# Two-layer graph attention: reordered transposes, gate quarters on VectorE, reordered preparation

## What was changed

In the loop (gate of group j by seven products, group i in layer 0): SyncE issues the transposes of the next group's state before the load of x1 and before the transposes of the probabilities. Each gate quarter is read from its accumulator by VectorE, with the bias added in the first of its products; the four copies by ScalarE and the two bias additions by GpSimd are gone. The second half of K is read before the normalisation of the second tile of layer 1's output. ScalarE recomputes the kept state ahead of the normalisation, GpSimd adds one output bias later, and the scale of the next group's rows comes between two parts of the output. In the preparation, the gate weights' quarters are stored later, with waits to match, and their terms are made earlier.

```diff
 # SyncE
+                    if seven_gate(j):
+                        after_held(sp, transposes_held, v_psum, 2 * i + 2)
+                        transpose_rows(0, 0, ht0_hi, i + 1)
+                        transpose_rows(0, 1, ht0_lo, i + 1)
                     after_alone(sp, eye_made, full_made[1], 2 * j + 2)
                     after_alone(sp, eye_made, x1_moved, DMA * (2 * j + 2))
                     sp.dma_start(x1, x_g[i]).then_inc(x1_moved, DMA)
...
-                if nxt:
+                if nxt and not (mid and seven_gate(j)):
                     after_held(sp, transposes_held, v_psum, 2 * i + 2)
                     transpose_rows(0, 0, ht0_hi, i + 1)
                     transpose_rows(0, 1, ht0_lo, i + 1)
...
                 elif third:
+                    store_gate_quarters()
                     gate_residents()
 # VectorE
-                def add_gate(n):
-                    t, half = ((0, 0), (1, 1), (1, 0))[n]
-                    dve.wait_ge(g_psum, g_before(j) + 4 + n)
-                    dve.wait_ge(gate_copied, 4 * (j - 2) + 1 + n)
-                    nc.vector.scalar_tensor_tensor(gate[:, t, columns(half)], gate_place(3 + n), col(w_undo, WG),
-                                                   gate[:, t, columns(half)], ALU.mult, ALU.add)\
-                        .then_inc(gate_summed, 1)
+                def gate_quarter(form):
+                    t, half, made = {0: (0, 0, 0), 1: (1, 1, 0), 2: (1, 0, 0), 3: (0, 0, 1), 4: (1, 1, 2),
+                                     6: (0, 1, 0), 5: (1, 0, 3)}[form]
+                    dve.wait_ge(g_psum, g_before(j) + form + 1)
+                    if made:
+                        dve.wait_ge(g_ready, g_before(j) + made)
+                    else:
+                        dve.wait_ge(y_ready, 2 * p + 2)
+                    nc.vector.scalar_tensor_tensor(gate[:, t, columns(half)], gate_place(form), col(w_undo, WG),
+                                                   gate[:, t, columns(half)] if made else bg_row[:, columns(half)],
+                                                   ALU.mult, ALU.add).then_inc(g_ready, 1)
...
+                if last and not (mid and seven_gate(j)):
                     output_first(1, p)
                 if now:
                     dve.wait_ge(k_psum, 2 * i + 2)
                     biased_columns(1, pair_prj[1], kt, bk_col, col(w_undo, WK), k_ready)
+                if last and mid and seven_gate(j):
+                    output_first(1, p)
...
                     h_low(0)
                     h_source(0)
                     h_target(0)
+                    gate_quarter(0)
                     h_low(1)
+                    gate_quarter(1)
                     h_source(1)
+                    gate_quarter(2)
                     h_target(1)
                     split_source_and_target()
-                    add_gate(0)
+                    gate_quarter(3)
                     context_low(0)
-                    add_gate(1)
+                    gate_quarter(4)
...
-                    add_gate(2)
+                    gate_quarter(6)
+                    gate_quarter(5)
 # ScalarE
+                if last and seven_gate(j):
+                    h_from_kept(0, p)
                 if mid:
                     act.wait_ge(shift_ready[1], j + 1)
...
                 if last and seven_gate(j):
-                    h_from_kept(0, p)
...
-                if mid and seven_gate(j):
-                    copy_gate(0)
-                    copy_gate(1)
-                    copy_gate(2)
...
-                    if seven_gate(j):
-                        copy_gate(3)
 # GpSimd
-                    if seven_gate(j):
-                        add_gate_bias(0)
-                        add_gate_bias(1)
```

More of the change, by code:

```diff
@@ L551, in build_two_layer_gnn @@
         state_landed = sem("state_landed")
-        gate_copied = sem("gate_copied")
-        gate_summed = sem("gate_summed")
         block = ctx.enter_context(nc.Block())
@@ L596, in build_two_layer_gnn @@
         HIGH_STORED, FIRST_LOW_STORED, TERMS_STORED, ALL_STORED = 3 * DMA, 5 * DMA, 8 * DMA, 16 * DMA
-        GATE_HIGH_STORED, GATE_STORED = 27 * DMA, 32 * DMA
+        GATE_HIGH_STORED, GATE_TERMS_STORED, GATE_STORED = 19 * DMA, 24 * DMA, 32 * DMA
         CLOSED = 2 * DMA * (2 + 3 * (GROUPS - 4)) + 16 * DMA
@@ L699, in first_forms @@
                 def first_forms():
-                    sp.wait_ge(forms_stored, GATE_STORED)
+                    sp.wait_ge(forms_stored, GATE_TERMS_STORED)
                     for n, form in ((1, B11), (2, B21), (3, T3), (0, T2)):
@@ L704, in gate_forms @@
                 def gate_forms():
+                    sp.wait_ge(forms_stored, GATE_STORED)
                     for n, form in enumerate((B11, T3, T2, B21)):
@@ L835, in one @@
                 elif third:
-                    store_gate_quarters()
                     store_gate_highs()
@@ L981, in project_h @@
                         if t:
-                            pe.wait_ge(g_ready, 2 * p + 2)
+                            pe.wait_ge(g_ready, g_before(p) + 2)
                     else:
@@ L1070, in logit_operands @@
                     else:
-                        pe.wait_ge(g_ready, 2 * j + 1)
+                        pe.wait_ge(g_ready, g_before(j) + 1)
                     for t in range(T):
@@ L1157, in gate_form @@
                     elif n == 2:
-                        pe.wait_ge(gate_copied, 4 * s + 1)
+                        pe.wait_ge(g_ready, g_before(j) + 1)
                     elif n == 3:
@@ L1162, in gate_form @@
                         pe.wait_ge(weight_loaded[WF][0], 5 * DMA)
-                        pe.wait_ge(gate_copied, 4 * s + 3)
+                        pe.wait_ge(g_ready, g_before(j) + 3)
                     elif n == 6:
-                        pe.wait_ge(gate_summed, 3 * s + 2)
+                        pe.wait_ge(g_ready, g_before(j) + 5)
                     if n < 4:
@@ L1190, in form_product @@
                         pe.wait_ge(ct_ready, 2 * g + 1)
[L1191 to L1194, removed]
+                        pe.wait_ge(g_ready, g_before(g - 1) + 4 if seven_gate(g - 1) else g_before(g - 1) + 2)
                     elif n == 1:
                         if seven_gate(g - 1):
-                            pe.wait_ge(gate_copied, 4 * (g - 3) + 4)
+                            pe.wait_ge(g_ready, g_before(g - 1) + 6)
                         else:
@@ L1202, in form_product @@
                         if seven_gate(g - 1):
-                            pe.wait_ge(gate_summed, 3 * (g - 3) + 3)
+                            pe.wait_ge(g_ready, g_before(g - 1) + 7)
                         else:
@@ L1242, in project_output @@
                     elif mid:
-                        pe.wait_ge(g_ready, 2 * j + 2)
+                        pe.wait_ge(g_ready, g_before(j) + 2)
                     else:
@@ L1605, in scaled_scores @@
                     if isinstance(i, int) and i == 2:
-                        dve.wait_ge(forms_stored, GATE_STORED)
+                        dve.wait_ge(forms_stored, GATE_TERMS_STORED)
                     elif mid and seven_gate(j):
@@ L1717, in low_gate_term @@
                     dve.wait_ge(weight_hi, made_high(GATE_TERM, form))
-                    dve.wait_ge(terms_summed, 8)
+                    dve.wait_ge(terms_summed, 7 if form in (T1, T3) else 8)
                     nc.vector.scalar_tensor_tensor(gate_t_low[form], gate_term_of[form], col(w_scale, WG),
@@ L2012, in one @@
                     variance(0, rows, i + 1)
+                if isinstance(i, int) and i == 2:
+                    for form in (T1, T3, T2):
+                        low_gate_term(form)
                 if last:
-                    output_last(1, p)
+                    output_elu(1, p)
                 if nxt and not second:
                     offset(0, i + 1)
+                if last:
+                    output_gated(1, p)
                 if isinstance(i, int) and i == 2:
-                    for form in (T1, T3, T2, T4):
-                        low_gate_term(form)
+                    low_gate_term(T4)
                 if now:
@@ L2322, in high_state @@
                         .then_inc(state_hi, 1)
[L2324 to L2332, removed]
                 def gate_tanh(t):
-                    act.wait_ge(g_ready, 2 * j + t + 1)
+                    act.wait_ge(g_ready, g_before(j) + (6 + t if seven_gate(j) else 1 + t))
                     nc.scalar.activation(gate_of(j)[:, t, :], gate_of(j)[:, t, :], ACT.Tanh, scale=0.5)\
@@ L2404, in one @@
                     nc.scalar.activation(end_p[1], heads_of(pair_att[1]), ACT.Copy).then_inc(end_out_act, 1)
-                    act.wait_ge(g_ready, 2 * p + 2)
+                    act.wait_ge(g_ready, g_before(p) + 2)
                     nc.scalar.activation(gate_of(p)[:, 1, :], gate_of(p)[:, 1, :], ACT.Tanh, scale=0.5)\
@@ L2425, in one @@
                     output_parts(0, p)
```

(18 more changed lines are left out.)

## What the kernel has to compute

```python
h = relu(layernorm(x))
q, k, v = heads(h @ Wq + bq), heads(h @ Wk + bk), heads(h @ Wv + bv)      # 6 heads of 128
probs = softmax(q @ k.T / sqrt(128) + where(adj, 0, -9e15))
x = x + (probs @ v) @ Wf + bf
h = relu(layernorm(x))
hh = h @ W                                                               # 12 heads of 64
attn = leaky(tanh(hh) . w_src + (tanh(hh) . w_dst).T)
feat = elu(softmax(where(adj, attn, -999)) @ hh + b)
gate = sigmoid(h @ H_w.T + H_b)
x = x + gate * feat + (1 - gate) * h
```

## Baseline

| what | value |
|---|---|
| time, median of 3 | 2587.43 us (2586.86 to 2588.43) |
| profiled execution, its own time | 2591.12 us |
| its span in the profile | 2589.1 us |
| TensorE matmul (PE) busy | 2434.9 us, 94% |
| VectorE (DVE) busy | 2169.2 us, 84% |
| ScalarE (ACT) busy | 1149.9 us, 44% |
| GpSimd (POOL) busy | 998.8 us, 39% |
| share of 16 DMA engines, queue 1 | 66.6% |
| mean granted TensorE clock | 0.984 of full speed |

### One profiled run, no edit

The page is one execution under the profiler, slowest core; times in us unless marked ns, Lnnn a source line. Parts: engine busy times, 40 slices in busy tenths (PEclk is TensorE's granted clock), DMA queues, the critical chain, the costliest instruction groups (busy, mean ns, idle before and its releaser), DMA issues.

```text
span 2589.1 us, 58735 instructions
## 1 busy us (share of the span) xinstructions
PE 2434.9 (94%) x22408; PEld 1720.3 (66%) x22439; DVE 2169.2 (84%) x3120; ACT 1149.9 (44%) x1528; POOL 998.8 (39%) x649
## 2 busy tenths in 40 slices
PE   7897999999999999999999999999999999999997
PEld 6664766666766666766667666667666667666665
DVE  7867888888888888888888888888888888888868
ACT  6434434444434444434444434444444444444434
POOL 0234423444333444333444234443234443344431
PEclk9999999999999999999999999999999999999999
DMA  7377666767676766666776666776667666767662
GB/s 251 99 179 214 166 195 166 205 205 192 180 195 166 210 209 178 189 180 183 211 206 168 199 169 198 208 196 176 193 169 212 205 189 185 197 167 212 205 160 50
DMA packets 755674, 481.25 MB, mean 186 GB/s; under 512 B 611760, under 2 KB 636336, under 8 KB 755632
## 3 DMA queue, kind: packets, MB, share of 16 engines
q1 hardware_dynamic: 755632, 480.65, 66.6%
HBM read 277.59 MB, written 34.60 MB: 121 GB/s over the span
## 4 chain that ended last, share of the span: by engine, by line
issue 31%; DVE 24%; SPq 12%; ACT 12%; POOL 8%; PE 6%; DMA 6%; POOLq 0%; ACTq 0%; DVEq 0%
SPq L671 6%; SPq L665 6%; DMA w_lo<-forms 4%; DVE p_place L1625 3%; PE pair_prj L1181 2%; DVE arena L1535 2%; DVE bn_out L1422 2%; DVE arena L1543 2%; PE pair_prj L900 2%; DVE arena L1532 2%; POOL arena L2674 2%; ACT arena L2162 2%; POOL arena L2623 2%; POOL arena L2628 2%; ACT arena L2444 2%
## 5 line engine op out<-in xcount | busy, mean ns | idle before, releaser
L900 PE MATMUL pair_prj<-w_hi,arena 128*128 128x256 f16 (+1 forms) x3432 | 806.6, 325 | 16.6 <-DVE p_place L1600 7.8
L900 PE MATMUL pair_prj<-w_lo,arena 128*128 128x256 f16 (+1 forms) x1716 | 557.9, 325 | 0.0
L900 PEld LDWEIGHTS pair_prj<-w_hi,arena 128*128 128x128 f16 x3432 | 335.9, 98 | 244.8 <-issue 20.6
L926 PE MATMUL pair_prj<-arena,w_hi 128*128 128x256 f16 x2376 | 394.2, 273 | 4.6 <-issue 2.5
L926 PE MATMUL pair_att<-arena,w_hi 128*128 128x256 f16 x2160 | 360.0, 273 | 0.0
L926 PE MATMUL pair_prj<-arena,w_lo 128*128 128x256 f16 x1188 | 324.7, 273 | 0.0
L2597 POOL TENSOR_TENSOR rstd<-var_eps,minus_half 128x2 f32<-128x2 f32 x62 | 87.2, 1407 | 543.7 <-DVE var_eps L1435 534.0
L926 PE MATMUL pair_att<-arena,w_lo 128*128 128x256 f16 x1080 | 294.4, 273 | 0.0
L1227 PE MATMUL pair_prj<-w_hi,arena 128*128 128x384 f16 x870 | 262.2, 335 | 11.3 <-DMA w_lo<-forms 9.5
L926 PEld LDWEIGHTS pair_prj<-arena,w_hi 128*128 128x128 f16 x2376 | 228.7, 98 | 31.6 <-issue 3.1
L900 PEld LDWEIGHTS pair_prj<-w_lo,arena 128*128 128x128 f16 x1716 | 168.1, 98 | 108.0 <-issue 0.6
(11 more groups left out here) (272 smaller groups left out, 5289.9 us busy)
## 6 DMA issues: line engine op xcount, KB each, us to landing
w_hi<-forms SPq DMA_DIRECT2D x353, 288.0 KB, 4.0
w_lo<-forms SPq DMA_DIRECT2D x353, 288.0 KB, 4.7
arena<-in_x SPq DMA_DIRECT2D x63, 768.0 KB, 4.7
out<-arena SPq DMA_DIRECT2D x64, 384.0 KB, 3.2
arena<-arena SPq DMA_DIRECT2D x31, 768.0 KB, 3.5
arena<-arena SPq DMA_TRANSPOSE x372, 3.2
forms<-w_lo SPq DMA_DIRECT2D x14, 288.0 KB, 3.5
forms<-w_hi SPq DMA_DIRECT2D x10, 288.0 KB, 4.0
```

What stands on the lines that cost most here:

```text
L900: mm = nc.tensor.matmul(pair[:, lo:hi], lhs(a, k), weight(m, k, b)[:, lo:hi], start=(k == 0 and n == 0), stop=(k == KT - 1 and n == 2))
L926: mm = nc.tensor.matmul(pair[:, c * 256:(c + 1) * 256], weight(m, k, a)[:, o:o + P], (ht0_hi, ht0_lo)[b][:, k, :], start=(k == 0 and n == ...
```

## Expected

TensorE was taken to bound the loop, with 94% of the span matmul. Terms 64.2 + 9.5 + 9 = 83 us in 27 steps, 86 us in 28, less 8, gave about 78 us off: 2509 us, range 2490 to 2545.

## On the chip

Change in run time: -3.4%.

The changed kernel takes 2499.68 us (2497.14 to 2502.45, 4 runs) against 2587.93 us (2586.86 to 2593.66, 4 runs): a ratio of 0.9655, 95% interval 0.9637 to 0.9672, or 88 us less.

The account below looks back on a forecast made before the run.

Parts of the forecast that it names:

- TensorE's wait for the load of a gate form: Gate products in the loop wait 27 times in 2100 us, 64.2 us or 2.4 us a step; this should go.
- 9.5 us behind it: Output products in the loop also wait for loads of forms, 9.5 us in 27 steps; this should go too.
- The transposes' new place: Next state's four transposes, about 5.3 us, fill SyncE's idle time; the last gate form's load comes some 5 us earlier.
- The idle time that the prediction named: SyncE's queue stands idle after the load of x1 at 1251.50 until the probabilities are ready at 1255.55.
- half of the 17.7 us that the scores wait: Scores lose 17.7 us to VectorE's reading of K; reading K before layer 1's output should return about half.
- About 8 us kept for waits on VectorE: Waiting kept in the sum, about 8 us in all, because VectorE's waits on other engines limit its room.
- Four gate quarters: VectorE takes over four quarter-width reads, about 2.4 us a step; the GpSimd additions that go compete less with it.
- The way to a slower time: Late low half, transposes delay the probabilities, context products wait: 2.5 us a step lost, near 2657 us; slower 0.04.
- Preparation a few us either way: The preparation, ahead of the loop, gives a few microseconds either way.

## Review

### Why the prediction was right in its time and wrong in its parts

The prediction was 2509 us with a range of 2490 to 2545, faster with a chance of 0.93; the kernel takes 2499.68 us. That the total is so near is luck: a wait of TensorE that was put about 32 us too small and a gain from the clock of 29 to 35 us that had no term cancel, and so do the cost of a later load of x1 and its remedy, which the prediction did not name either.

The main cause of the outcome is a pair of orders: the next state's transposes issued ahead of the load of x1 and of the probabilities' transposes, in time in which SyncE's queue stood idle, and GpSimd's two output bias additions to x1 moved back, the first behind both pairs of products and the second behind the logit terms. With these two alone the kernel went from 2589.2 to 2519.2 us, 70 us of the 88: TensorE's waits fell from 3.4 to 1.9 us in each of the loop's 28 steps, and the stretches at the lower clock that followed them, estimated at 29 us, did not come. The transposes alone gave 2584.16 us (beside 2588.88), all parts without the transposes 2589.04 us, and the changed kernel with the bias additions put back 2559.36 us.

- **TensorE's wait for the load of a gate form, 64.2 us, should go, and 9.5 us behind it: right.** The load is issued about 5 us earlier relative to the probabilities' transposes, and both waits are absent from the loop.
- **The transposes' new place alone should turn that into time: wrong, and the step that failed.** With only that edit the waits for forms vanish, and the time is 2584.16 us. The idle time that the prediction named, 3.6 us behind the load of x1, is shorter than the 5.3 us of transposes; they fit because the change puts them ahead of that load, where the queue stood idle for another 3.1 us. This moves the load of x1 to 7.5 us after the copy of x1 before it, instead of 3.6 us. GpSimd then stood 1.6 us a step for x1, VectorE 2.5 us for the products behind, TensorE 1.5 us for the logit terms. The prediction named no price for x1's load and none for GpSimd's new order, which is the part that lets the gain through (60 us when undone).
- **K read ahead of layer 1's output should return half of the 17.7 us that the scores wait: not shown as a gain.** The scores' wait is gone from the loop whole, but the projection behind the scores now waits 40.3 us for the low part of V. With the two orders alone the scores wait 32.9 us and the output products 16.2 us, and V costs 0.4 us once. K's order alone was not tried.
- **About 8 us kept for waits on VectorE: mis-sized.** They measured 40.3 us, at the low part of V, which the prediction did not see.
- **No term for the clock: missed.** In 17 of 28 steps of the kernel before, the form's wait was followed by a stretch at the lower clock. With the waits gone the loop keeps the full clock, and TensorE's busy time falls by 34.8 us. This about pays for the item before.
- **Four gate quarters cost VectorE 2.4 us a step and relieve contention with GpSimd: right in both, as far as it went; no number stood for the second.** Four operations cost 2.1 us; the low halves of the sums, which ran beside GpSimd's gate additions, shrank from 1.48 and 1.63 to 0.55 us each, 2.0 us. With everything in the loop but the quarters the kernel took 2542.39 us, so they are worth 43 us where all else is in place; without them the reordering of K, output and kept state costs 23 us on top of the two orders. Which of these three parts costs it was not tried. In the traces that reordering brings contention of another kind: two operations of VectorE on 128 x 2 values now run beside GpSimd's additions and take 3.2 instead of 0.7 us together, in the changed kernel too.
- **The way to a slower time, the context products waiting for the probabilities, did not come:** 0.9 us, once.
- **Preparation a few us either way: right,** 0.8 us.

What limits the changed kernel stays open: with VectorE's leaky relu cut by 1.34 us a step, a step went only from 75.06 to 74.90 us, and VectorE began to wait 0.8 us a step for TensorE. So VectorE's work at that place is not the limit by itself; that TensorE and VectorE hold each other is the reading of these waits, and no other cut was tried.

### What to carry to other kernels

When a transfer is moved ahead in an in-order queue, list every transfer that it passes and ask who uses those: here the passed load of x1 fed an addition that stood ahead of urgent work on another engine, and took nearly all of the gain until that addition was moved. Price a wait of TensorE with the clock after it as well as with its length. Two halves of a change that measure next to nothing apart (4.7 us for the transposes, none for all the rest) were worth 88 us together, so do and undo parts in pairs before calling one of them useless.

### What the runs showed that was not expected

- Very small operations of VectorE can take as long as an addition of GpSimd beside them and end with it. With K, output and kept state reordered but the gate quarters left out, VectorE's operation on 128 x 2 values in the layer normalisation took 0.17 us at one place and 1.44 us at another (VectorE's timeline):

```profile
1269.22 0.17 DVE L1439 TENSOR_SCALAR var_eps<-mean_var 128x2 f32<-128x2 f32 x1
...
1294.19 1.44 DVE L1439 TENSOR_SCALAR var_eps<-mean_var 128x2 f32<-128x2 f32 x1
```

GpSimd's timeline at the second place:

```profile
1293.79 1.81 POOL L2638 TENSOR_TENSOR arena<-arena 128x768 f32<-128x768 f32 x1
```

The small operation ends at 1295.63, GpSimd's addition at 1295.60. The changed kernel has this one as well (1.44 us), and another that follows in the normalisation (VectorE, then GpSimd):

```profile
1324.22 1.76 DVE L1441 SCALAR_TENSOR_TENSOR shift<-mean_var,rstd 128x2 f32<-128x2 f32 x1 [0.59 <-POOL rstd L2599]
1324.16 1.80 POOL L2630 TENSOR_TENSOR arena<-arena 128x768 f32<-128x768 f32 x1
```

With the two orders alone these two took 0.50 and 0.16 us:

```profile
1262.24 0.16 DVE L1444 SCALAR_TENSOR_TENSOR shift<-mean_var,rstd 128x2 f32<-128x2 f32 x1 [0.59 <-POOL rstd L2601]
1285.47 0.50 DVE L1439 TENSOR_SCALAR var_eps<-mean_var 128x2 f32<-128x2 f32 x1
1267.30 1.82 POOL L2632 TENSOR_TENSOR arena<-arena 128x768 f32<-128x768 f32 x1 [5.09 <-ACT arena L2207]
```

There GpSimd's addition waits 5.09 us for the kept state that ScalarE recomputes and so comes after the small operation; with the kept state recomputed earlier this wait is gone, and the two run together. That makes (1.44 - 0.50) + (1.76 - 0.16) = 2.5 us more of VectorE's time a step. In VectorE's order the first of them stands shortly ahead of the low part of V (1.43 us from 1272.38; V's at 1277.66, in the step before), for which TensorE then waits 1.44 us, so part of that wait may come from it. What the two cost in time was not tried.

- In the kernel before, TensorE's lower clock did not follow the longest waits alone: a wait of 2.13 us was followed by it in one step and one of 2.85 us was not in another.
